# One recurrence, four stages a step: undivided oscillator stages and a loop body of ten chunks

## The chip, the core and the metric

The program runs on one core of one Trainium2 chip. Its time is the device time of one execution in microseconds (us). The kernel before takes 6552.28 us, the median of 3 runs (6550.01 to 6560.67).

An engine in this text is one of PE (TensorE: matmuls; PEld is its loading of weights), DVE (VectorE), ACT (ScalarE), POOL (GpSimd) and SP (SyncE). Each follows its own instruction stream in order; semaphores order them against each other.

## The reference, cut to what matters

`x` is 4 x 512 x 512 (batch, time, width). Four layers follow each other, each added to `x`. The first two are recurrences over the 512 time steps, and the change touches these alone:

```python
def _derivative(q, p, drive, coupling, bias):
    i_couple = jnp.tanh(q) @ coupling.T
    dq = q - q ** 3 / 3.0 - p + drive + i_couple + bias
    dp = EPSILON * (q + ALPHA - BETA * p)
    return (dq, dp)
...
dq1, dp1 = _derivative(q, p, drive, coupling, bias)
dq2, dp2 = _derivative(q + 0.5 * DT * dq1, p + 0.5 * DT * dp1, drive, coupling, bias)
dq3, dp3 = _derivative(q + 0.5 * DT * dq2, p + 0.5 * DT * dp2, drive, coupling, bias)
dq4, dp4 = _derivative(q + DT * dq3, p + DT * dp3, drive, coupling, bias)
...
gi = x @ W_ih + b_ih
gh = h @ W_hh + b_hh
r = jax.nn.sigmoid(i_r + h_r)
z = jax.nn.sigmoid(i_z + h_z)
n = jnp.tanh(i_n + r * h_n)
h_new = (1.0 - z) * n + z * h
```

The first piece is an oscillator, integrated with four stages a time step; the state `q` is clipped to +-20 after each step. The second is a GRU cell, whose input is `x` plus the oscillator's output. Layers 3 and 4 are attention blocks with a normalisation that is modulated by a condition (layer 4 has an MLP too); they run after the recurrences and are not changed.

## The kernel before, in words

**One loop, two recurrences.** `recurrence` runs both recurrences together. Time is cut into chunks of 8 steps (`CH`). In a step the oscillator is at time t and the GRU at t - 17, so that its input is there. Chunk 0 has the oscillator alone, chunk 1 adds the input product of the GRU (`pe_gates_in`), chunks 2 to 63 have everything, and the last two have the GRU alone. `chunks` issues them on each engine: chunks 0 and 1 and the last two as plain code, chunks 2 to 63 as a loop `eng.Fori(2, NCH)` whose body is one chunk, so 62 passes with 61 jumps back. Each of PE, ACT, POOL and DVE has this loop in its own stream.

**Numbers.** The state is held transposed, 128 partitions x 16 columns (4 blocks `k` of the width x 4 batches). Weights and operands are split into a high and a low part in 16 bits. A product of the oscillator is 16 matmuls of `coupling_lo` with the high part of the tanh (`pe_low`, L165) and 16 matmuls of `coupling_hi` with both parts (`pe_high`, L187).

**A stage of the oscillator, before.** It is worked in two halves of 8 columns. DVE adds up three terms for the half (`add_up`, L436: two from the product and one, `PRE`, without it). ACT takes the tanh of the half into 16 bits (L266). After both halves ACT takes the tanh of all 16 columns in 32 bits (L270) and the square (L274); DVE subtracts for the low part (`tanh_low`, L414), makes the cube (L420) and `PRE` (L428). PE starts `pe_low` when the first half's tanh is there, and needs the second for its last 8 matmuls; `pe_high` waits for `tanh_low`. Each half of a product signals `mm_done`, each half of a sum `q_ready`.

**What lies around it.** After the products of stages 0, 1 and 2 PE takes 32, 36 and 28 of the GRU's 96 matmuls (`GRU_AFTER`, L198), and after stage 3 18 matmuls of the input product (L210). DVE and ACT have the GRU's elementwise work woven in by hand: in stage 3 DVE makes `s1`, `s2` (L379, L383), waits for ACT's sigmoid (`rz`, L282), makes `m1` and `m2` (L387, L390); in stage 0 of the next step ACT takes the candidate's tanh (`gru_candidate`, `nn`, L236), which DVE multiplies (`on`, L359) ahead of its `tanh_low`; then come the new GRU state and its parts (`h_parts`, L363 and L367), for which the GRU's first matmul waits. After stage 3 DVE clips the state (L472). POOL works on the terms that are linear in the state (L290, L293 in each stage; `p_state` L329 and L300, L304 after DVE's `p_new`, L460).

What orders this is the order in which each engine's code is written, and the semaphores.

Of the kernel before, what the change touches and what calls it, by code (L numbers as in the profile page):

```python
# [13 lines left out]
LAG = 2 * CH  # L14
NCH = T // CH
G3 = 3 * K
WSCALE = 256.0
# [54 lines left out]
def recurrence(nc, ctx, sems, phase_block, XT, q0, coupling, bias0, w_ih, w_hh, b_ih, b_hh, hn_bias, x, later):  # L72
# [68 lines left out]
    def kcols(tile, a, b):  # L141
        return tile[:, a * B:b * B]
# [9 lines left out]
    PRE = OSC[:, 512:1024].rearrange("p (h x) -> p h x", h=2)[:, :, 0:HC]  # L152
    TERMS = [OSC[:, 768 * h:768 * (h + 1)].rearrange("p (t x) -> p x t", t=3)[:, 0:HC, :] for h in range(2)]

# [5 lines left out]
    def pe_low(z, s):  # L160
        c, prev = sets[z], sets[1 - z]

        def mm(m, k, start):
            h, col = m // HB, m % HB * B
            nc.tensor.matmul(OUT[h][:, 0, col:col + B], C[1][:, k, m * P:(m + 1) * P], TX[s % 2][:, k, 0:B],  # L165
                             start=start, stop=False, skip_group_check=True)

        nc.tensor.wait_ge(c["hi_ready"], 2 * s + 1)
        for h in range(2):
            if h == 1:  # L170
                nc.tensor.wait_ge(*((c["q_ready"], 2 * s) if s else (prev["q_ready"], 8)))
            for k in range(*half[0]):
                for m in range(*half[h]):
                    mm(m, k, k == 0 and m == half[h][0])
        nc.tensor.wait_ge(c["hi_ready"], 2 * s + 2)
        for k in range(*half[1]):
            for m in range(K):
                mm(m, k, False)

    def pe_high(z, s):  # L180
        c = sets[z]
        nc.tensor.wait_ge(c["lo_ready"], s + 1)
        for h in range(2):
            for m in range(*half[h]):
                for k in range(K):
# [3 lines left out]
                                         stop=(m == half[h][1] - 1 and k == K - 1), skip_group_check=True)  # L189
            r.then_inc(c["mm_done"], 1)  # L190

# [58 lines left out]
    def act_step(z, t, osc, gru, xs=None):  # L250
# [6 lines left out]
        for s in range(4):  # L257
            if osc:
                q = Q[s][z] if s else RAW
                held = SUM[s - 1]  # L260
                for i, (a, b) in enumerate(half):
                    if s == 0:
                        nc.scalar.wait_ge(prev["q_ready"], 7 + i)
                    else:
                        nc.scalar.wait_ge(c["q_ready"], 2 * s - 1 + i)
                    nc.scalar.activation(TX[s % 2][:, a:b, 0:B], kcols(q, a, b).rearrange("p (k b) -> p k b", b=B),  # L266
                                         ACT.Tanh, scale=1 / held).then_inc(c["hi_ready"], 1)
                    if gru and s == 0 and i == 0:
                        gru_candidate(z)
                nc.scalar.activation(T32[:, :], q[:, :], ACT.Tanh, scale=1 / held).then_inc(c["t32_ready"], 1)  # L270
                if s == 0:

                    nc.scalar.wait_ge(prev["clipped"], 1)
                nc.scalar.activation(SQ[:, :], Q[s][z][:, :], ACT.Square,  # L274
                                     scale=(WSCALE / 3 / held ** 3) ** 0.5).then_inc(c["sq_ready"], 1)
                if s == 0:
                    nc.scalar.mul(QOUT[:, :], Q[0][z][:, :], 1 / held).then_inc(c["out_ready"], 1)
            if xs is not None and s < 3:
# [29 lines left out]
    def pool_step(z, t, osc, gru):  # L308
# [9 lines left out]
        if osc:  # L318
            if not (isinstance(t, int) and t == 0):
                pool_x1(z, t, QOUT)  # L320
            nc.gpsimd.wait_ge(c["q_ready"], 2)
            nc.gpsimd.wait_ge(c["lin"], 2)
            pool_add_part(z, 2, Q[1][z], 2)
            nc.gpsimd.wait_ge(c["q_ready"], 4)
            nc.gpsimd.wait_ge(c["lin"], 4)
# [67 lines left out]
    def dve_step(z, t, j, osc, gru, xs=None):  # L393
# [36 lines left out]

        def add_up(s, i):
            out = RAW if s == 3 else Q[s + 1][z]
            if i == 0:
                nc.vector.wait_ge(c["pre_ready"], s + 1)
            nc.vector.wait_ge(c["mm_done"], 2 * s + 1 + i)
            nc.vector.tensor_reduce(kcols(out, *half[i]), TERMS[i], AX.X, ALU.add).then_inc(c["q_ready"], 1)  # L436

        for s in range(4):
# [17 lines left out]
            else:  # L456

                nc.vector.wait_ge(c["lin"], 6)
                nc.vector.wait_ge(c["q_ready"], 6)
                stt(PNEW[:, :], Q[3][z][:, :], COEF_P, LIN[z][:, 4, :], ALU.mult, ALU.add).then_inc(c["p_new"], 1)  # L460
# [5 lines left out]
                gru_part(gates)  # L466
            add_up(s, 0)
            if s == 3:
                gru_part(gates)
            add_up(s, 1)  # L470
        nc.vector.wait_ge(c["q_ready"], 8)
        nc.vector.tensor_scalar(Q[0][1 - z][:, :], RAW[:, :], CLAMP * SUM[3], -CLAMP * SUM[3], ALU.min, ALU.max  # L472
# [7 lines left out]
    def chunks(eng, step):  # L480
# [5 lines left out]
        yield  # L486
        with eng.Fori(2, NCH) as c:
            chunk(c, True, True, True)
        chunk(NCH, False, True, True)
        chunk(NCH + 1, False, False, True)  # L490
# [41 lines left out]
    def _(dve):  # L532
# [9 lines left out]
        for n, (w, cols) in enumerate([(C, D), (WI, 3 * D), (WH, 3 * D)]):  # L542
# [3 lines left out]
            for k in range(K):  # L546
# [15 lines left out]
                                       ).then_inc(sets[1]["drive_ready"], 1)  # L562
        nc.vector.tensor_scalar(RAW[:, :], Q[0][1][:, :], SUM[3], None, ALU.mult).then_inc(sets[1]["q_ready"], 8)  # L563
        nc.vector.tensor_scalar(Q[0][0][:, :], Q[0][1][:, :], SUM[3], None, ALU.mult).then_inc(sets[1]["clipped"], 1)
# [1123 lines left out]
```

## Time and profile before

| | us |
|---|---|
| median of 3 runs | 6552.28 |
| the profiled execution, whole | 6592.32 |
| its span, from the first to the last instruction | 6590.5 |
| PE busy | 5654.1 (86% of the span) |
| PE weight loads busy | 4441.8 (67%) |
| DVE busy | 3883.8 (59%) |
| ACT busy | 2550.0 (39%) |
| POOL busy | 2323.5 (35%) |

The profiled execution is 40 us longer than the median of the timed runs. The recurrences take the stretch from about 64 us to about 4060 us; in it the granted clock of TensorE is 1.00. Matmuls are pipelined, so that the busy time of PE says little; the weight loads (PEld) of 128 x 128 follow each other at a steady distance where nothing holds them, and a gap between them with its releaser tells what PE waited for. "issue" as a releaser means that the engine waited for nothing that the profile shows. A row of a timeline gives the start in us, the duration in us, the engine, the line, the operation, what is written from what, the number of instructions merged in it, and in brackets the idle time ahead of it with what ended it. The line of the clip, L472, stands once in each step, and so the distances of its rows are the lengths of steps.

### The profile page before, as it was taken

Reading aid. Unit: us, or ns where it says so; the run is one execution under the profiler, and the core shown is the slowest. Engines: PE = TensorE matmul, PEld = TensorE weight load, DVE = VectorE, ACT = ScalarE, POOL = GpSimd, SP = SyncE. Lnnn points to the kernel's source line nnn. Section 1 sums busy time; section 2 is a strip of 40 time slices with the busy share of each in tenths; the row PEclk is TensorE's granted clock in tenths of the full one; section 3 lists DMA queues with packets and bytes.
Section 4 is the critical chain, followed back from the end, with each engine's and each line's share of the span. In section 5 each row is a group of like instructions: output and inputs, shape, how many; then the busy total and the mean of one; then the engine's idle time right before and its main releaser. Section 6 shows DMA issues by size and latency. Waiting matters only on the chain. (4 is left out here: it accounts for less than half of the span.)

```text
span 6590.5 us, 323755 instructions
## 1 busy us (share of the span) xinstructions
PE 5654.1 (86%) x135392; PEld 4441.8 (67%) x135392; DVE 3883.8 (59%) x18227; ACT 2550.0 (39%) x12703; POOL 2323.5 (35%) x7530
## 2 busy tenths in 40 slices
PE   4988988988988889889889887667776999999599
PEld 4888888888888888888888886222223555555244
DVE  5655656666656556556656554555653777777633
ACT  2434434444444344344434442333431555555311
POOL 3444444444444444444444442000001333333300
PEclk9999999999999999999999999788886999999799
DMA  2000000000000000000000000000001444443200
GB/s 111 5 4 5 4 4 4 5 4 5 4 5 4 4 5 4 4 4 4 5 4 4 5 4 3 20 20 12 11 17 58 81 84 80 84 84 66 69 13 13
DMA packets 329598, 153.03 MB, mean 23 GB/s; under 512 B 281136, under 2 KB 318000, under 8 KB 327216
## 3 DMA queue, kind: packets, MB, share of 16 engines
q1 hardware_dynamic: 328368, 133.41, 9.0%
q8 instruction: 1165, 19.09, 1.2%
q14 instruction: 65, 0.53, 0.0%
HBM read 49.46 MB, written 4.19 MB: 8 GB/s over the span
## 5 line engine op out<-in xcount | busy, mean ns | idle before, releaser
L165 PE MATMUL osc<-tanh_parts,coupling_lo 128*128 128x4 f16 x32768 | 1194.7, 166 | 401.5 <-issue 278.2
L165 PEld LDWEIGHTS osc<-tanh_parts,coupling_lo 128*128 128x128 f16 x32768 | 1048.1, 104 | 452.2 <-issue 359.8
L266 ACT ACTIVATE tanh_parts<-q 128x8 f16<-128x8 f32 x3072 | 527.5, 207 | 1897.6 <-DVE q L436 1897.3
L187 PE MATMUL osc<-tanh_parts,coupling_hi 128*128 128x8 f16 x32768 | 1194.6, 168 | 54.4 <-issue 27.8
L187 PEld LDWEIGHTS osc<-tanh_parts,coupling_hi 128*128 128x128 f16 x32768 | 1044.6, 104 | 95.2 <-DVE tanh_parts L414 45.0
L436 DVE TENSOR_REDUCE q<-osc 128x8 f32<-128x24 f32 x3072 | 483.6, 182 | 829.1 <-PE osc L187 812.3
L198 PE MATMUL gates<-h_parts,w_hh_lo 128*128 128x8 f16 x24576 | 807.5, 168 | 36.6 <-DVE h_parts L367 35.5
L198 PE MATMUL gates<-h_parts,w_hh_hi 128*128 128x8 f16 x24576 | 807.9, 168 | 10.7 <-issue 9.0
L198 PEld LDWEIGHTS gates<-h_parts,w_hh_lo 128*128 128x128 f16 x24576 | 734.6, 104 | 38.9 <-DVE h_parts L367 37.0
L198 PEld LDWEIGHTS gates<-h_parts,w_hh_hi 128*128 128x128 f16 x24576 | 739.3, 104 | 15.0 <-issue 14.8
L290 POOL TENSOR_TENSOR linear_part<-q,coef 128x64 f32<-128x64 f32 (+2 forms) x1536 | 445.7, 290 | 852.2 <-DVE q L436 554.4
L414 DVE TENSOR_TENSOR tanh_parts<-tanh,tanh_parts 128x16 f16<-128x16 f32 x2048 | 457.6, 223 | 447.0 <-ACT tanh L270 393.6
L293 POOL TENSOR_TENSOR linear<-linear,linear_part 128x64 f32<-128x64 f32 (+2 forms) x1536 | 444.3, 289 | 120.2
L428 DVE TENSOR_TENSOR osc<-linear,cube 128x16 f32<-128x16 f32 x2048 | 449.1, 219 | 36.9 <-POOL linear L304 0.3
L420 DVE SCALAR_TENSOR_TENSOR cube<-sq,q 128x16 f32<-128x16 f32 x2048 | 431.8, 211 | 0.0
L274 ACT ACTIVATE sq<-q 128x16 f32<-128x16 f32 x2048 | 408.4, 199 | 0.0
L329 POOL TENSOR_SCALAR p_state<-p_new 128x16 f32<-128x16 f32 x512 | 102.2, 200 | 801.4 <-DVE p_new L460 801.4
L270 ACT ACTIVATE tanh<-q 128x16 f32<-128x16 f32 x1536 | 306.7, 200 | 0.0
L210 PE MATMUL gi<-x_lo,w_ih_hi 128*128 (+1 forms) x3072 | 275.7, 188 | 15.2 <-issue 7.7
L282 ACT ACTIVATE rz<-s 128x32 f32<-128x32 f32 x512 | 117.4, 229 | 431.4 <-DVE s L383 431.4
L266 ACT ACTIVATE tanh_parts<-q_raw 128x8 f16<-128x8 f32 x1024 | 204.4, 201 | 138.1 <-DVE q_raw L563 61.1
L1508 DVE TENSOR_REDUCE l_negmax<-l_pa 128x1 f32<-128x512 f32 x256 | 173.8, 691 | 140.2 <-PE l_pa L1360 139.8
(243 smaller groups left out, 10319.4 us busy)
## 6 DMA issues: line engine op xcount, KB each, us to landing
l_w_head<-in_qkv_w SPq DMA_DIRECT2D x48, 256.0 KB, 3.5
l_stage<-in_w SPq DMA_DIRECT2D x8, 1024.0 KB, 5.3
l_q_stack<-l_more_prob SPq DMA_DIRECT2D x192, 32.0 KB, 1.8
l_k_stack<-l_more_prob SPq DMA_DIRECT2D x192, 32.0 KB, 1.9
l_ada_w<-in_ada_w SPq DMA_DIRECT2D x1, 6144.0 KB, 17.3
x_time_major<-in_x SPq DMA_DIRECT2D x1, 4096.0 KB, 12.4
l_w_head<-in_out_w SPq DMA_DIRECT2D x16, 256.0 KB, 4.6
l_probT<-l_prob_parts SPq DMA_TRANSPOSE x256, 3.1
```

The source lines that it names most:

```text
L165: nc.tensor.matmul(OUT[h][:, 0, col:col + B], C[1][:, k, m * P:(m + 1) * P], TX[s % 2][:, k, 0:B], start=start, stop=False, skip_group_che ...
L187: r = nc.tensor.matmul(OUT[h][:, :, col:col + B], C[0][:, k, m * P:(m + 1) * P], TX[s % 2][:, k, :].rearrange("p (t b) -> p t b", t=2), st ...
L198: r = nc.tensor.matmul(PG[:, m * 8:m * 8 + 8], WH[w][:, k, m * P:(m + 1) * P], HX[:, k, :], start=(n == 0), stop=(n == len(gru_list) - 1), ...
L266: nc.scalar.activation(TX[s % 2][:, a:b, 0:B], kcols(q, a, b).rearrange("p (k b) -> p k b", b=B), ACT.Tanh, scale=1 / held).then_inc(c["hi ...
L270: nc.scalar.activation(T32[:, :], q[:, :], ACT.Tanh, scale=1 / held).then_inc(c["t32_ready"], 1)
L274: nc.scalar.activation(SQ[:, :], Q[s][z][:, :], ACT.Square, scale=(WSCALE / 3 / held ** 3) ** 0.5).then_inc(c["sq_ready"], 1)
L290: nc.gpsimd.tensor_tensor(PART[:, first:5, :], wide(q[:, :]), COEF[n][:, first:5, :], ALU.mult).then_inc(sets[z]["lin"], 1)
L293: nc.gpsimd.tensor_tensor(LIN[z][:, first:5, :], LIN[z][:, first:5, :], PART[:, first:5, :], ALU.add).then_inc(sets[z]["lin"], 1)
L414: nc.vector.tensor_tensor(TX[s % 2][:, :, B:2 * B], T32[:, :].rearrange("p (k b) -> p k b", b=B), TX[s % 2][:, :, 0:B], ALU.subtract).then ...
L420: stt(CUBE[:, :], SQ[:, :], rate, Q[s][z][:, :], ALU.subtract, ALU.mult).then_inc(c["cube_done"], 1)
L428: nc.vector.tensor_tensor(PRE, LIN[z][:, s, :].rearrange("p (h x) -> p h x", h=2), halves(CUBE), ALU.subtract).then_inc(c["pre_ready"], 1)
L436: nc.vector.tensor_reduce(kcols(out, *half[i]), TERMS[i], AX.X, ALU.add).then_inc(c["q_ready"], 1)
```

## The change

Two things change, both in `recurrence`.

1. The stages of the oscillator are no longer in halves. `add_up` is one reduction of 16 columns, the tanh in 16 bits is one activation of 16 columns, `pe_low` has one wait and then its 16 matmuls, `pe_high` signals once. In stage 0 ACT's `gru_candidate`, which stood between the two half tanhs, stands behind the square.
2. Chunks 2 and 3 become plain code, and the loop over the other 60 chunks has a body of ten chunks: 6 passes with 5 jumps back.

```diff
+PEEL, BODY = 4, 10
...
-    TERMS = [OSC[:, 768 * h:768 * (h + 1)].rearrange("p (t x) -> p x t", t=3)[:, 0:HC, :] for h in range(2)]
+    TERMS = OSC[:, :].rearrange("p (h t x) -> p h x t", h=2, t=3)[:, :, 0:HC, :]
...
-        nc.tensor.wait_ge(c["hi_ready"], 2 * s + 1)
-        for h in range(2):
-            if h == 1:
-                nc.tensor.wait_ge(*((c["q_ready"], 2 * s) if s else (prev["q_ready"], 8)))
-            for k in range(*half[0]):
-                for m in range(*half[h]):
-                    mm(m, k, k == 0 and m == half[h][0])
-        nc.tensor.wait_ge(c["hi_ready"], 2 * s + 2)
-        for k in range(*half[1]):
+        nc.tensor.wait_ge(c["hi_ready"], s + 1)
+        for k in range(K):
             for m in range(K):
-                mm(m, k, False)
+                mm(m, k, k == 0 and m % HB == 0)
...
-            r.then_inc(c["mm_done"], 1)
+        r.then_inc(c["mm_done"], 1)
...
-                for i, (a, b) in enumerate(half):
-                    if s == 0:
-                        nc.scalar.wait_ge(prev["q_ready"], 7 + i)
-                    else:
-                        nc.scalar.wait_ge(c["q_ready"], 2 * s - 1 + i)
-                    nc.scalar.activation(TX[s % 2][:, a:b, 0:B], kcols(q, a, b).rearrange("p (k b) -> p k b", b=B),
-                                         ACT.Tanh, scale=1 / held).then_inc(c["hi_ready"], 1)
-                    if gru and s == 0 and i == 0:
-                        gru_candidate(z)
+                if s == 0:
+                    nc.scalar.wait_ge(prev["q_ready"], 4)
+                else:
+                    nc.scalar.wait_ge(c["q_ready"], s)
+                nc.scalar.activation(TX[s % 2][:, :, 0:B], q[:, :].rearrange("p (k b) -> p k b", b=B),
+                                     ACT.Tanh, scale=1 / held).then_inc(c["hi_ready"], 1)
...
                 if s == 0:
+                    if gru:
+                        gru_candidate(z)
...
-        def add_up(s, i):
+        def add_up(s):
             out = RAW if s == 3 else Q[s + 1][z]
-            if i == 0:
-                nc.vector.wait_ge(c["pre_ready"], s + 1)
-            nc.vector.wait_ge(c["mm_done"], 2 * s + 1 + i)
-            nc.vector.tensor_reduce(kcols(out, *half[i]), TERMS[i], AX.X, ALU.add).then_inc(c["q_ready"], 1)
+            nc.vector.wait_ge(c["pre_ready"], s + 1)
+            nc.vector.wait_ge(c["mm_done"], s + 1)
+            nc.vector.tensor_reduce(halves(out), TERMS, AX.X, ALU.add).then_inc(c["q_ready"], 1)
...
-            add_up(s, 0)
+            add_up(s)
             if s == 3:
                 gru_part(gates)
-            add_up(s, 1)
...
-        with eng.Fori(2, NCH) as c:
+        for c in range(2, PEEL):
             chunk(c, True, True, True)
+        with eng.Fori(0, (NCH - PEEL) // BODY) as n:
+            for c in range(BODY):
+                chunk(n * BODY + (PEEL + c), True, True, True)
```

The other lines of the diff set the counts of `q_ready` that POOL and DVE wait for to the new numbers.

On ACT, in the loop, from the sigmoid of one step to the square of stage 1 of the next, before (`q_raw` is the sum of stage 3, `tanh_parts` the 16-bit tanh, `tanh` the 32-bit one, `nn` the GRU's candidate):

```order
L282 ACTIVATE rz<-s 128x32
L284 ACTIVATE one_minus_z<-rz 128x16
L266 ACTIVATE tanh_parts<-q_raw 128x2x4
L236 ACTIVATE nn<-m 128x16
L266 ACTIVATE tanh_parts<-q_raw 128x2x4
L270 ACTIVATE tanh<-q_raw 128x16
L274 ACTIVATE sq<-q_1 128x16
L277 ACTIVATE q_out<-q_1 128x16
```

The same place on ACT now:

```order
L275 ACTIVATE rz<-s 128x32
L277 ACTIVATE one_minus_z<-rz 128x16
L259 ACTIVATE tanh_parts<-q_raw 128x4x4
L261 ACTIVATE tanh<-q_raw 128x16
L265 ACTIVATE sq<-q_1 128x16
L230 ACTIVATE nn<-m 128x16
L270 ACTIVATE q_out<-q_1 128x16
```

The two half tanhs became one, and `nn` moved from between them to behind the square, past the wait for the clip that the square has.

On DVE, from `m1` in stage 3 to `h_parts` in stage 0 of the next step, before:

```order
L387 TENSOR_TENSOR m<-rz,s 128x16
L436 TENSOR_REDUCE q_raw<-osc 128x8
L390 TENSOR_TENSOR m<-m,gi 128x16
L436 TENSOR_REDUCE q_raw<-osc 128x8
L472 TENSOR_SCALAR q_1<-q_raw 128x16
L441 ISA
L441 SCALAR_TENSOR_TENSOR drive<-x_time_major,biasq 128x16
L359 TENSOR_TENSOR on<-one_minus_z,nn 128x16
L414 TENSOR_TENSOR tanh_parts<-tanh,tanh_parts 128x4x4
L363 TENSOR_TENSOR h_parts<-on,zh 128x4x4
```

The same place on DVE now:

```order
L380 TENSOR_TENSOR m<-rz,s 128x16
L428 TENSOR_REDUCE q_raw<-osc 128x16
L383 TENSOR_TENSOR m<-m,gi 128x16
L463 TENSOR_SCALAR q_1<-q_raw 128x16
L433 ISA
L433 SCALAR_TENSOR_TENSOR drive<-x_time_major,biasq 128x16
L352 TENSOR_TENSOR on<-one_minus_z,nn 128x16
L407 TENSOR_TENSOR tanh_parts<-tanh,tanh_parts 128x4x4
L356 TENSOR_TENSOR h_parts<-on,zh 128x4x4
```

One reduction of 16 columns stands where the first of 8 stood; the second, behind `m2`, is gone. `on`, which needs `nn`, still stands ahead of `tanh_low`.

On PE, the end of a chunk in the loop, before:

```order
L187 MATMUL osc<-tanh_parts,coupling_hi 128x2x4 x16
L210 MATMUL gi<-x_lo,w_ih_hi 128x32 x2
L210 MATMUL gi<-x_hi,w_ih_lo 128x32 x4
L210 MATMUL gi<-x_hi,w_ih_hi 128x32 x4
L210 MATMUL gi<-x_lo,w_ih_hi 128x32 x4
L210 MATMUL gi<-x_hi,w_ih_lo 128x32 x4
L487 REGISTER_ALU
L487 COMPARE_AND_BRANCH
```

The end of a chunk within the new body, on PE:

```order
L181 MATMUL osc<-tanh_parts,coupling_hi 128x2x4 x16
L204 MATMUL gi<-x_lo,w_ih_hi 128x32 x2
L204 MATMUL gi<-x_hi,w_ih_lo 128x32 x4
L204 MATMUL gi<-x_hi,w_ih_hi 128x32 x4
L204 MATMUL gi<-x_lo,w_ih_hi 128x32 x4
L204 MATMUL gi<-x_hi,w_ih_lo 128x32 x4
L166 MATMUL osc<-tanh_parts,coupling_lo 128x4 x16
```

The matmuls are the same; the branch between two chunks is gone, except behind every tenth.

## Rows read from the trace of the kernel before

**Rows 1.** Timeline of DVE: the clip L472, one row a step.
```profile
69.48 0.17 DVE L472 TENSOR_SCALAR q<-q_raw 128x16 f32<-128x16 f32 x1
...
157.78 0.17 DVE L472 TENSOR_SCALAR q<-q_raw 128x16 f32<-128x16 f32 x1
165.06 0.17 DVE L472 TENSOR_SCALAR q<-q_raw 128x16 f32<-128x16 f32 x1
...
214.58 0.17 DVE L472 TENSOR_SCALAR q<-q_raw 128x16 f32<-128x16 f32 x1
225.55 0.17 DVE L472 TENSOR_SCALAR q<-q_raw 128x16 f32<-128x16 f32 x1
...
4003.95 0.17 DVE L472 TENSOR_SCALAR q<-q_raw 128x16 f32<-128x16 f32 x1
```

**Rows 2.** Timeline of PEld: behind the loop's first jump back.
```profile
218.00 0.51 PEld L165 LDWEIGHTS osc<-tanh_parts,coupling_lo 128*128 128x128 f16 x16 [3.61 <-issue]
...
220.89 0.13 PEld L165 LDWEIGHTS osc<-tanh_parts,coupling_lo 128*128 128x128 f16 x2 [0.72 <-issue]
```

**Rows 3.** Waits of PEld, 66 to 215 us: waiter, releaser, total, times, longest.
```profile
PEld osc L165 <- ACT tanh_parts L266: 26.7, 61, 0.6
```

**Rows 4.** Waits of PEld, 217 to 4000 us.
```profile
PEld osc L165 <- issue: 296.1, 199, 3.9
```

**Rows 5.** DMA queues, 158 to 215 us: packets, MB, share.
```profile
q8 instruction: 16, 0.26, 2.0%
q14 instruction: 5, 0.04, 0.2%
```

**Rows 6.** DMA queues, 217 to 4000 us (the only queue).
```profile
q8 instruction: 1035, 16.96, 1.9%
```

**Rows 7.** Reductions, grouped by line: count, busy us, mean ns, idle before.
```profile
L436 DVE TENSOR_REDUCE q<-osc 128x8 f32<-128x24 f32 x3072 | 483.6, 182 | 829.1 <-PE osc L187 812.3 <-issue 0.2
...
L1508 DVE TENSOR_REDUCE l_negmax<-l_pa 128x1 f32<-128x512 f32 x256 | 173.8, 691 | 140.2 <-PE l_pa L1360 139.8
```

**Rows 8.** Timeline of all engines, one step in the loop: stages 2 to 3.
```profile
2005.76 0.18 DVE L460 SCALAR_TENSOR_TENSOR p_new<-q,linear 128x16 f32<-128x16 f32 x1
...
2006.31 0.35 POOL L300 TENSOR_TENSOR linear<-p_state,coef 128x80 f32<-128x80 f32 x1
2006.37 0.33 DVE L428 TENSOR_TENSOR osc<-linear,cube 128x16 f32<-128x16 f32 x1
```

**Rows 9.** The same timeline, from the sum of stage 3 to the next GRU product.
```profile
2007.19 0.18 DVE L436 TENSOR_REDUCE q_raw<-osc 128x8 f32<-128x24 f32 x1
...
2007.40 0.17 DVE L436 TENSOR_REDUCE q_raw<-osc 128x8 f32<-128x24 f32 x1
...
2007.52 0.21 ACT L236 ACTIVATE nn<-m 128x16 f32<-128x16 f32 x1
...
2007.61 0.17 DVE L472 TENSOR_SCALAR q<-q_raw 128x16 f32<-128x16 f32 x1
...
2007.67 0.51 PEld L165 LDWEIGHTS osc<-tanh_parts,coupling_lo 128*128 128x128 f16 x16 [0.24 <-ACT tanh_parts L266]
...
2007.84 0.17 DVE L359 TENSOR_TENSOR on<-one_minus_z,nn 128x16 f32<-128x16 f32 x1
...
2007.93 0.32 POOL L290 TENSOR_TENSOR linear_part<-q,coef 128x64 f32<-128x64 f32 x1 [0.57 <-DVE q L472]
...
2007.97 0.31 DVE L414 TENSOR_TENSOR tanh_parts<-tanh,tanh_parts 128x16 f16<-128x16 f32 x1
...
2008.33 0.32 POOL L293 TENSOR_TENSOR linear<-linear,linear_part 128x64 f32<-128x64 f32 x1
2008.34 0.51 PEld L187 LDWEIGHTS osc<-tanh_parts,coupling_hi 128*128 128x128 f16 x16 [0.16 <-DVE tanh_parts L414]
...
2008.61 0.16 DVE L367 TENSOR_TENSOR h_parts<-h,h_parts 128x16 f16<-128x16 f32 x1
...
2008.82 0.93 PEld L198 LDWEIGHTS gates<-h_parts,w_hh_lo 128*128 128x128 f16 x32
```

More of the change, by code:

```diff
@@ L160, in pe_low @@
     def pe_low(z, s):
-        c, prev = sets[z], sets[1 - z]
+        c = sets[z]
         def mm(m, k, start):
@@ L320, in pool_step @@
                 pool_x1(z, t, QOUT)
-            nc.gpsimd.wait_ge(c["q_ready"], 2)
+            nc.gpsimd.wait_ge(c["q_ready"], 1)
             nc.gpsimd.wait_ge(c["lin"], 2)
             pool_add_part(z, 2, Q[1][z], 2)
-            nc.gpsimd.wait_ge(c["q_ready"], 4)
+            nc.gpsimd.wait_ge(c["q_ready"], 2)
             nc.gpsimd.wait_ge(c["lin"], 4)
@@ L458, in dve_step @@
                 nc.vector.wait_ge(c["lin"], 6)
-                nc.vector.wait_ge(c["q_ready"], 6)
+                nc.vector.wait_ge(c["q_ready"], 3)
                 stt(PNEW[:, :], Q[3][z][:, :], COEF_P, LIN[z][:, 4, :], ALU.mult, ALU.add).then_inc(c["p_new"], 1)
@@ L466, in dve_step @@
                 gru_part(gates)
-            add_up(s, 0)
+            add_up(s)
             if s == 3:
                 gru_part(gates)
-            add_up(s, 1)
-        nc.vector.wait_ge(c["q_ready"], 8)
+        nc.vector.wait_ge(c["q_ready"], 4)
         nc.vector.tensor_scalar(Q[0][1 - z][:, :], RAW[:, :], CLAMP * SUM[3], -CLAMP * SUM[3], ALU.min, ALU.max
@@ L562, in _ @@
                                        ).then_inc(sets[1]["drive_ready"], 1)
-        nc.vector.tensor_scalar(RAW[:, :], Q[0][1][:, :], SUM[3], None, ALU.mult).then_inc(sets[1]["q_ready"], 8)
+        nc.vector.tensor_scalar(RAW[:, :], Q[0][1][:, :], SUM[3], None, ALU.mult).then_inc(sets[1]["q_ready"], 4)
         nc.vector.tensor_scalar(Q[0][0][:, :], Q[0][1][:, :], SUM[3], None, ALU.mult).then_inc(sets[1]["clipped"], 1)
```

## The prediction

> **What bounds the kernel now.** I read the slices first (the recurrences fill the first 0.6 of the span and have TensorE at the full clock), then a timeline filtered to the clip, of which there is one a step. Its distances show the whole case. In chunks 0 and 1 a step takes (157.78 - 69.48) / 15 = 5.89 us. In the loop's first pass the first step takes 7.28 us and the next seven (214.58 - 165.06) / 7 = 7.07 us each, 56.80 us for the chunk. All later passes are longer: (4003.95 - 214.58) / 61 = 62.12 us on average [rows 1]. So each of the 61 jumps back costs 5.32 us, 325 us in all. The first pass has the same work, its first step's larger share for ACT included; only the jump is missing.
>
> The timeline of the weight loads shows what the jump costs: PE sits for 3.61 us, released by nothing the profile shows, and 2.9 us on for another 0.72 us [rows 2]. Before the first jump PE waits for ACT and DVE alone [rows 3]; after it "issue" leads with 296.1 us in 199 waits [rows 4], over three for each jump, so smaller waits follow the two big ones. The DMA queues say what is waited for. In the first pass q8 brings 16 packets of 16 KB and q14 5 of 8 KB [rows 5]; from then on q8 alone goes on, 1035 packets, some 17 a pass, and q14 brings nothing [rows 6]. I read this as PE's code being loaded anew in each pass, and the shorter code of DVE, ACT and POOL staying where it is. The Trainium skill says the same (Runtime: NRT & Kernel Launch, section Instruction fetch mechanics): prefetch is sequential, and a taken branch to a page that isn't held waits for a fetch. The trace agrees, with 3.61 us.
>
> Within a straight step PE is nearly full. It has two gaps: ahead of `pe_low` of stage 0 (0.24 us, for ACT's tanh) and ahead of its `pe_high` (0.16 us, for `tanh_low`) [rows 9]. From the GRU's matmuls in stage 0 to the input product the weight loads follow each other without a gap. So of the stages only the passage from stage 3 to stage 0 can set the time.
>
> **The change part by part.**
>
> *Jumps taken away.* 61 become 5. 56 x 5.32 = 298 us less.
>
> *The five that stay.* Each keeps its 5.32 us, which stands in the 325. It can cost more for two reasons. DVE, ACT and POOL now have ten times the code in the loop and will load it anew too. They would stall beside PE, for about the same 3.61 us; what is late is then DVE's work ahead of `pe_high`, some 0.4 us by the distance from `on` to `pe_high` (7.84 to 8.34) [rows 9]. At worst one of them has a second stall behind the first, as PE has, of up to 3.61 us. Also, of the 5.32 us only 4.33 are the two visible stalls; 0.99 lie in the next seven steps, 0.14 a step. If that goes on through the other 72 steps of the body, it is 10.2 us more. Bounds 0 and 13.8 us a jump; I take half of the 10.2 and 0.4, 5.5 us, 27 us in all. The skill's page speaks against the longer body here: it gives most engines room for 512 instructions, which the ten-chunk code of DVE, ACT and POOL exceeds. By it the loads of these three return with each jump, which is the 0.4 to 3.61 us just priced.
>
> *One sum in place of two.* A reduction costs 182 ns for 24 elements and 691 ns for 512 [rows 7], so 1.04 ns an element: 207 ns for 48, 25 ns more than the second half alone took, and the sum of both starts when that second half did. In stages 0 to 2 PE is busy with the GRU's matmuls and hides this. The sum of stage 2 has one way round that cover: `p_new` follows it, POOL's L300 follows that, and DVE's L428, which starts 0.06 us behind L300, takes 0.33 us, ending with L300 (6.66 and 6.70), where a DVE operation of 16 columns takes 0.18 [rows 8]. Behind L428 hang `s2`, the sigmoid, `m1` and the sum of stage 3. So 25 ns go through.
>
> *One tanh in stage 0.* Before, `pe_low` started at 7.67, 0.30 behind the end of the first half's sum (7.19 + 0.18) [rows 9]. Now that sum ends at 7.19 + 0.21 = 7.40, and `pe_low` starts at 7.70, with all of its operand there. That is hidden, since `pe_high` starts at 8.34 and `pe_low` takes 0.5.
>
> *`nn` behind the square.* This is the piece that can cost. The clip waits for the whole sum, which now ends at 7.40 and not at 7.57: it moves from 7.61 to 7.44. The square follows it at 7.65, `nn` 0.1 later, 7.75 to 7.96 (before 7.52 to 7.73), and `on` at 8.00 (before 7.84). `tanh_low`, 0.13 behind `on`, starts at about 8.10 (before 7.97). But it took 0.31 us because it started just behind POOL's L290 (7.93) and ended with it; L290 follows the clip and moves to about 7.76 to 8.08, so `tanh_low` should take 0.17 as `on` does. It ends at about 8.27; before, 8.28. So `pe_high` stays. Behind it `h_parts` falls into POOL's L293 (now 8.15 to 8.47) and is held to about 8.50, and the last of the GRU's parts, before at 8.61, comes at about 8.63; the GRU's first matmul waits for it (8.61 + 0.16 to 8.82) [rows 9]. The skill has a rule for these stretched operations (SBUF — State Buffer, section Who interferes with whom): a DVE instruction with two SBUF inputs and a GpSimd instruction that reads SBUF block each other, the first to start wins. The trace agrees, with 0.31 and 0.33 us against 0.17 and 0.18.
>
> Sum for a step: 0.025 + 0.02 = 0.045 at most on this line, less where a gap absorbs one of them; I take 0.03. Bounds: if `tanh_low` is still held it ends at 8.41, 0.13 later, with the 25 ns +0.15; if L428 gets ahead of L300 in the changed order, it is 0.15 shorter and all behind it comes earlier, -0.15. 496 steps x 0.03 = 15 us; bounds -74 and +74.
>
> *Chunks 0 and 1.* Without GRU matmuls nothing covers the stages. Each pays the 25 ns, and `pe_low` can't use the first half early: 8 weight loads (0.51 us for 16) are 0.21 us at most. Bounds 0 and 4 x 0.24 us a step; I take half, 0.5 x 16 = 8 us.
>
> Sum: -298 + 27 + 15 + 8 = -248 us on the profiled execution's 6592.3. That execution stands 40 us above the median; I take the same difference off the median: 6552.3 - 248 = 6304.
>
> **The rivals.**
>
> *Code only just in time* (0.20). The small waits behind a jump show that PE's code can arrive late without a jump. With a stream of ever changing code for four engines they could run through all 496 steps: 0.14 x 496 = 69 us, of which 25 are counted: 6348. For it: 199 waits for 61 jumps. Against it: in the first pass, with q14's packets beside q8's, the steps stay at 7.07.
>
> *A shorter step* (0.11). L428 ahead of L300, or the earlier square and 32-bit tanh, take 0.12 off each step: 60 in place of +15 us, 6229. For it: a margin of 0.06 us. Against it: POOL's and DVE's rows move by the same 25 ns.
>
> *Slower: code of DVE, ACT and POOL stalls at each packet* (0.04). These three now load code all the time, by rows 5 5 packets of 8 KB a chunk. If each made its engine wait 3.61 us on the path, 62 x 5 x 3.61 = 1119 us, 7423 in all; it loses the gain from 248 / 310 = 0.8 us a packet on. Against it: five such packets in the first pass cost nothing there.
>
> *The change doesn't take the stall away* (0.03): were it a matter of the chunk's first step (the evacuation of the input product), it would stay, and 15 + 8 us come on top: 6575. Against it: that step's 7.28 us in the first pass.
>
> **How the numbers follow.** The forecast has 0.62 with its own range 6265 to 6345. The bounds of the terms reach from 6304 - 27 - 89 - 8 = 6180 to 6304 + 42 + 59 + 7 = 6412; all ends at once are unlikely, and with the first two rivals 8 in 10 lie within 6225 to 6370. Within 0.2%, about what a measurement can tell from no change, lies between 6539 and 6565, between the cases. Faster 0.94, same 0.01, slower 0.05.
>
> **What would show it.** Clips 7.05 to 7.15 us apart over whole bodies, with five steps of some 11 us and more; "issue" waits of PEld under 60 us in all up to the last clip; q14 busy through the loop; one reduction of about 207 ns a stage; `tanh_low` of stage 0 behind POOL's L290 at about 0.17 us. I am wrong in the jumps if stalls of 3 us appear more than five times, in the code stream if "issue" comes at every packet, and in the step if the distance inside a body leaves 6.95 to 7.22.

## The result and the profile after

The changed kernel took 6382.9 us (median of four runs, 6377.7 to 6386.3) beside 6551.8 us for the kernel before (four runs, 6550.0 to 6560.7). The ratio is 0.9739 with a 95% interval of 0.9722 to 0.9756: faster by 169 us, 2.6%. The forecast was 6304 us with a range of 6225 to 6370. The sign was right; the time came out 79 us above the forecast and 13 us above the range.

The page after shows the same picture by slices: the recurrences still fill the first 0.6 of the span, with a granted clock of 1.00 for TensorE up to the last clip, as before, and PE is still the busiest engine there. So the difference has to be read from the clip's distances, as before. This is the timeline of DVE filtered to the clip, now L463 (columns: start in us, duration, engine, line, operation and tiles).

```profile
70.09 0.17 DVE L463 TENSOR_SCALAR q<-q_raw 128x16 f32<-128x16 f32 x1
...
168.90 0.17 DVE L463 TENSOR_SCALAR q<-q_raw 128x16 f32<-128x16 f32 x1
176.09 0.17 DVE L463 TENSOR_SCALAR q<-q_raw 128x16 f32<-128x16 f32 x1
...
284.88 0.17 DVE L463 TENSOR_SCALAR q<-q_raw 128x16 f32<-128x16 f32 x1
...
864.03 0.17 DVE L463 TENSOR_SCALAR q<-q_raw 128x16 f32<-128x16 f32 x1
877.38 0.17 DVE L463 TENSOR_SCALAR q<-q_raw 128x16 f32<-128x16 f32 x1
...
3793.06 0.17 DVE L463 TENSOR_SCALAR q<-q_raw 128x16 f32<-128x16 f32 x1
```

Against the same view of before [rows 1] four things are to be seen.

- A step in straight code takes 176.09 - 168.90 = 7.19 us, where it took 7.07. The forecast was 7.10.
- The first body, 80 steps without a jump, takes 864.03 - 284.88 = 579.15 us. Eighty steps of 7.19 are 575.2, so 4.0 us a body go elsewhere.
- The five bodies that begin with a jump take (3793.06 - 864.03) / 5 = 585.81 us each, so a jump costs 6.66 us. The step behind the first one has 13.35 us (864.03 to 877.38). The 6.66 us are on top of the 4.0 us, which a body with a jump has too.
- In chunks 0 and 1 a step takes (168.90 - 70.09) / 15 = 6.59 us, where it took 5.89.

What a jump is now shows in the timeline of all engines behind the first one; the bracket is the idle time before the row and what ended it.

```profile
864.03 0.17 DVE L463 TENSOR_SCALAR q<-q_raw 128x16 f32<-128x16 f32 x1
867.73 0.22 ACT L259 ACTIVATE tanh_parts<-q_raw 128x16 f16<-128x16 f32 x1 [3.80 <-issue]
...
867.88 0.32 POOL L283 TENSOR_TENSOR linear_part<-q,coef 128x64 f32<-128x64 f32 x1 [3.91 <-issue]
...
868.10 0.17 DVE L433 SCALAR_TENSOR_TENSOR drive<-x_time_major,biasq 128x16 f32<-128x16 f32 x1 [3.89 <-issue]
...
868.52 0.51 PEld L166 LDWEIGHTS osc<-tanh_parts,coupling_lo 128*128 128x128 f16 x16 [4.55 <-ACT tanh_parts L259]
...
871.76 0.58 PEld L192 LDWEIGHTS gates<-h_parts,w_hh_lo 128*128 128x128 f16 x19 [1.95 <-issue]
```

Before, the long stand was PE's alone, 3.61 and 0.72 us behind the first jump [rows 2]. Now ACT, POOL and DVE stand for 3.80 to 3.91 us side by side, released by nothing that the profile shows; PE waits for ACT's tanh, and 3 us on PE has a second stall of 1.95 us. The other four jumps look alike: 3.31 to 4.53 us on these three engines and 1.70 to 1.81 us for PE's second stall. At the last of them PE's first stand, 4.60 us, is put down to "issue" and not to ACT, so PE still stands by itself too. The DMA queues say the same. From 285 to 3793 us (packets, MB, share):

```profile
q8 instruction: 922, 15.11, 1.8%
q14 instruction: 324, 2.65, 0.2%
```

The queue q14, which was silent behind the first pass [rows 6], now goes on through the loop. I read this as the longer code of these three engines no longer staying where it is. The room for 512 instructions that the Trainium skill gives most engines (Runtime: NRT & Kernel Launch, section Instruction fetch mechanics), weighed in the prediction, agrees with that. Inside the bodies the loading costs little. The waits of the weight loads from 284 to 3800 us (waiter, releaser, total us, times, longest) are:

```profile
PEld osc L166 <- ACT tanh_parts L259: 146.1, 407, 4.5
PEld gates L192 <- issue: 16.6, 33, 2.0
...
PEld osc L166 <- issue: 7.5, 10, 4.6
PEld gi L204 <- issue: 3.9, 18, 0.5
...
PEld osc L181 <- issue: 2.6, 10, 0.4
```

"issue" is down from 296.1 us in 199 waits ahead of `pe_low` alone [rows 4] to 30.6 us in 71 ahead of all four groups (16.6 + 7.5 + 3.9 + 2.6). The wait for ACT's tanh is now the leading one, 0.36 us on average (146.1 / 407), with the waits of up to 4.5 us behind the jumps in it. For the reductions the page's groups have (times | busy us, mean ns of one | idle time before them):

```profile
L428 DVE TENSOR_REDUCE q<-osc 128x16 f32<-128x48 f32 x1536 | 318.8, 208 | 786.0 <-PE osc L181 730.0
```

One of 208 ns stands where two of 182 ns stood [rows 7]; 207 was forecast.

Last, the passage that the prediction called the only one that can set the time, with the way into it from stage 2: the timeline of all engines in one step, from the product of stage 2 to the next GRU product.

```profile
2010.47 0.50 PEld L181 LDWEIGHTS osc<-tanh_parts,coupling_hi 128*128 128x128 f16 x16
...
2011.17 0.21 DVE L428 TENSOR_REDUCE q<-osc 128x16 f32<-128x48 f32 x1 [0.68 <-PE osc L181]
...
2012.04 0.36 POOL L293 TENSOR_TENSOR linear<-p_state,coef 128x80 f32<-128x80 f32 x1
2012.10 0.33 DVE L421 TENSOR_TENSOR osc<-linear,cube 128x16 f32<-128x16 f32 x1
...
2012.93 0.20 DVE L428 TENSOR_REDUCE q_raw<-osc 128x16 f32<-128x48 f32 x1
...
2013.48 0.32 POOL L283 TENSOR_TENSOR linear_part<-q,coef 128x64 f32<-128x64 f32 x1 [0.38 <-DVE q L463]
2013.50 0.20 ACT L230 ACTIVATE nn<-m 128x16 f32<-128x16 f32 x1
...
2013.73 0.17 DVE L352 TENSOR_TENSOR on<-one_minus_z,nn 128x16 f32<-128x16 f32 x1 [0.26 <-ACT nn L230]
2013.82 0.17 DVE L407 TENSOR_TENSOR tanh_parts<-tanh,tanh_parts 128x16 f16<-128x16 f32 x1
2013.88 0.32 POOL L286 TENSOR_TENSOR linear<-linear,linear_part 128x64 f32<-128x64 f32 x1
2014.00 0.23 DVE L356 TENSOR_TENSOR h_parts<-on,zh 128x16 f16<-128x16 f32 x1
...
2014.58 0.93 PEld L192 LDWEIGHTS gates<-h_parts,w_hh_lo 128*128 128x128 f16 x32
```

The product of stage 2 and its sum in the trace of before, in the step that rows 8 and 9 show (one row for both halves of the sum):

```profile
2004.84 0.50 PEld L187 LDWEIGHTS osc<-tanh_parts,coupling_hi 128*128 128x128 f16 x16
...
2005.32 0.33 DVE L436 TENSOR_REDUCE q<-osc 128x8 f32<-128x24 f32 x2 [0.56 <-PE osc L187]
```

From the sum of stage 3 to the GRU's first product it is 2014.58 - 2012.93 = 1.65 us; before, 2008.82 - 2007.19 = 1.63 [rows 9]. That half of the passage is as forecast. From the sum of stage 2 to that of stage 3, by `p_new`, POOL's L293 and the held L421 (0.33 us), it is 2012.93 - 2011.17 = 1.76 us. Before, the second half of the sum ends at 2005.32 + 0.33 = 2005.65 and takes 0.18, so it starts at 2005.47, and it is 2007.19 - 2005.47 = 1.72. The largest part lies ahead of both, from the weight loads of the product to its sum: 2011.17 - 2010.47 = 0.70 us, where before it was 2005.47 - 2004.84 = 0.63.

### The profile page after: what moved, and what is told of

Same layout as the page of the kernel before. It is cut to its first block and busy times, and to the rows that moved or that the text cites. A ratio compares the mean times of both kernels' runs of the same rounds, so it can differ in the third digit from the quotient of the medians.

```text
span 6379.7 us, 318955 instructions
## 1 busy us (share of the span) xinstructions
PE 5677.1 (89%) x135392; PEld 4457.3 (70%) x135392; DVE 3577.8 (56%) x16179; ACT 2300.0 (36%) x10655; POOL 2344.7 (37%) x7530
## 5 line engine op out<-in xcount | busy, mean ns | idle before, releaser
L166 PEld LDWEIGHTS osc<-tanh_parts,coupling_lo 128*128 128x128 f16 x32768 | 1034.1, 104 | 266.0 <-ACT tanh_parts L259 192.8
L181 PE MATMUL osc<-tanh_parts,coupling_hi 128*128 128x8 f16 x32768 | 1176.7, 168 | 15.4 <-DVE tanh_parts L407 2.5
L259 ACT ACTIVATE tanh_parts<-q 128x16 f16<-128x16 f32 x1536 | 332.1, 216 | 1916.1 <-DVE q L428 1916.1
L428 DVE TENSOR_REDUCE q<-osc 128x16 f32<-128x48 f32 x1536 | 318.8, 208 | 786.0 <-PE osc L181 730.0
L283 POOL TENSOR_TENSOR linear_part<-q,coef 128x64 f32<-128x64 f32 (+2 forms) x1536 | 450.0, 293 | 511.4 <-DVE q L428 284.0
L407 DVE TENSOR_TENSOR tanh_parts<-tanh,tanh_parts 128x16 f16<-128x16 f32 x2048 | 376.3, 184 | 454.3 <-ACT tanh L261 398.7
L286 POOL TENSOR_TENSOR linear<-linear,linear_part 128x64 f32<-128x64 f32 (+2 forms) x1536 | 447.2, 291 | 120.2
L421 DVE TENSOR_TENSOR osc<-linear,cube 128x16 f32<-128x16 f32 x2048 | 443.8, 217 | 41.3 <-DVE cube L413 3.0
L413 DVE SCALAR_TENSOR_TENSOR cube<-sq,q 128x16 f32<-128x16 f32 x2048 | 370.4, 181 | 0.0
L1502 DVE TENSOR_REDUCE l_negmax<-l_pa 128x1 f32<-128x512 f32 x256 | 173.7, 691 | 139.2 <-PE l_pa L1354 138.7
L999 DVE TENSOR_REDUCE l_negmax<-l_pa 128x1 f32<-128x512 f32 x256 | 164.9, 683 | 103.9 <-PE l_pa L757 102.5
```

The source lines that it names most:

```text
L181: r = nc.tensor.matmul(OUT[h][:, :, col:col + B], C[0][:, k, m * P:(m + 1) * P], TX[s % 2][:, k, :].rearrange("p (t b) -> p t b", t=2), st ...
L259: nc.scalar.activation(TX[s % 2][:, :, 0:B], q[:, :].rearrange("p (k b) -> p k b", b=B), ACT.Tanh, scale=1 / held).then_inc(c["hi_ready"], 1)
L283: nc.gpsimd.tensor_tensor(PART[:, first:5, :], wide(q[:, :]), COEF[n][:, first:5, :], ALU.mult).then_inc(sets[z]["lin"], 1)
L286: nc.gpsimd.tensor_tensor(LIN[z][:, first:5, :], LIN[z][:, first:5, :], PART[:, first:5, :], ALU.add).then_inc(sets[z]["lin"], 1)
L407: nc.vector.tensor_tensor(TX[s % 2][:, :, B:2 * B], T32[:, :].rearrange("p (k b) -> p k b", b=B), TX[s % 2][:, :, 0:B], ALU.subtract).then ...
L413: stt(CUBE[:, :], SQ[:, :], rate, Q[s][z][:, :], ALU.subtract, ALU.mult).then_inc(c["cube_done"], 1)
```

## The experiments

The runs stood on three chips, so a time is compared with others on the same chip, and across chips by the step's length (the median of the steps in the loop, where no other is named). The kernel before has its own median on each: 6542.4 us for the first four runs, 6609.6 for the next three and 6538.2 for the last four.

### Which part brings what: before again, the loop alone, the stages alone

The first run is the kernel before, unchanged. Theory A was that its profiled execution had stood out by chance.

> The kernel before, unchanged. The trace that the prediction was drawn from was of an execution 40 us above the median of the timed runs. Theory A (that one execution stood out by chance, in its code loads): a new profiled execution lies within 15 us of 6552 and its loop passes average about 61.5 us, not 62.1. Theory B (the profile itself lengthens this kernel): the profiled execution again lies about 40 us above the timed runs.

It took 6536.1 us, 0.9994 (0.9984 to 1.0003) of before. Its profiled execution took 6531.3 us, where the one of before took 6592.3. That is 5 us below its own median and not 40 above it, so theory B fell. For theory A it is 21 us from 6552, where 15 were allowed, on a chip where before itself is 10 us faster. The clips of its loop:

```profile
157.40 0.17 DVE L472 TENSOR_SCALAR q<-q_raw 128x16 f32<-128x16 f32 x1
...
214.18 0.17 DVE L472 TENSOR_SCALAR q<-q_raw 128x16 f32<-128x16 f32 x1
...
3946.30 0.17 DVE L472 TENSOR_SCALAR q<-q_raw 128x16 f32<-128x16 f32 x1
```

The first pass is as long as before (56.78 and 56.80 us). The later ones take (3946.30 - 214.18) / 61 = 61.18 us and not 62.12. So a jump cost 4.40 us here and not 5.32, and the 0.94 us make 57 of the 61 us between the two executions. The price of the prediction's biggest term came from an execution with dear jumps. The two big stands are the same in both (the longest wait is 3.9 us); what differs more are the small waits behind them. From 217 to 4000 us all "issue" waits of the weight loads in the recurrences come to 374.3 us in 460 waits there, and to 309.7 us in 290 in the control.

Next, before's stages in halves in the new loop:

```diff
+PEEL, BODY = 4, 10
-        with eng.Fori(2, NCH) as c:
+        for c in range(2, PEEL):
             chunk(c, True, True, True)
+        with eng.Fori(0, (NCH - PEEL) // BODY) as n:
+            for c in range(BODY):
+                chunk(n * BODY + (PEEL + c), True, True, True)
```

> Stages in halves as before, loop body of ten chunks. Theory (the jump carries the gain, the stages a loss): steps inside the body at 7.07 us, small late loads of code of about 0.045 us a step as in the changed kernel, jumps about 6.4 us; 6383 - 496 x 0.117 - 16 x 0.70 = 6314 us. Rival (the long body slows the steps by itself, whatever the stages): steps at 7.19 us and 6383 us or within 10 of it.

It took 6320.0 us, 0.9659 (0.9644 to 0.9674), with steps of 7.078 us inside the bodies, for example:

```profile
307.55 0.17 DVE L473 TENSOR_SCALAR q<-q_raw 128x16 f32<-128x16 f32 x1
314.62 0.17 DVE L473 TENSOR_SCALAR q<-q_raw 128x16 f32<-128x16 f32 x1
```

So the long body doesn't slow the steps. The other half of the change, the new stages in the old loop (the same lines of the diff left out), was run beside it:

> Undivided stages, loop body of one chunk as before. Theory (the stages cost 0.117 us a step in the loop and 0.70 us in chunks 0 and 1): 6552 + 58 + 11 = 6621 us, and steps of 7.19 us in the first pass. Rival (the longer body is what lengthens the steps): 7.07 us in the first pass and 6552 us plus the 11 of chunks 0 and 1 at most. If part of the 0.117 us hides behind code that is late anyway, the loss is smaller, 6590 us.

It took 6615.9 us, 1.0111 (1.0096 to 1.0126). So the loop brings 222 us and the stages lose 73.6. A step in its first pass, without a jump near, is the changed kernel's:

```profile
175.34 0.17 DVE L463 TENSOR_SCALAR q<-q_raw 128x16 f32<-128x16 f32 x1
182.53 0.17 DVE L463 TENSOR_SCALAR q<-q_raw 128x16 f32<-128x16 f32 x1
```

7.19 us in straight code, whatever the loop: the 0.12 us are the stages'. In this run alone, two of the eight steps of a pass take 7.35 and 7.37 us (medians), some 0.3 us a pass more; no run shows why.

### Where the 0.12 us are: the order of the two waits

The one sum waits for two semaphores, of POOL's and DVE's part (`pre_ready`) and of the product (`mm_done`). Before, the second half's reduction, on which the passage hangs, waited for the product alone. The programs as built list these waits:

```
before            L436 TENSOR_REDUCE q<-osc 128x8 [waits mm_done_1]
after             L428 TENSOR_REDUCE q<-osc 128x16 [waits mm_done_1,pre_ready_1]
waits swapped     L428 TENSOR_REDUCE q<-osc 128x16 [waits pre_ready_1,mm_done_1]
```

An instruction carries one of the two; the other stands ahead of it as a wait instruction of its own. In the changed kernel the one ahead is the wait for the product, which ends last. The traces agree: L427, the wait that is written second, stands in both as 2048 instructions of its own (21 ns each), one for each sum, and L427 is the wait for the product in the changed kernel and the one for `pre_ready` in the swapped one. The experiment swaps them:

```diff
-            nc.vector.wait_ge(c["pre_ready"], s + 1)
             nc.vector.wait_ge(c["mm_done"], s + 1)
+            nc.vector.wait_ge(c["pre_ready"], s + 1)
```

> The changed kernel, with the two waits ahead of the sum in the other order, so that the wait for the product is carried by the reduction itself and the wait for the third term stands as an instruction of its own. Theory (a wait that stands as an instruction of its own delays what follows by 0.064 us, and the single sum has put that on the path): the sum of stages 1 to 3 starts 0.04 and not 0.10 us behind the last matmul's end, steps shorten by about 0.065 us to 7.125, chunks 0 and 1 by 0.26 us a step: 6383 - 32 - 4 = 6347 us. Rival (the sum starts late because it reads all three banks of the product, or because the one signal comes at the end): nothing moves, 6383 us within 8.

It took 6346.6 us, 0.9698 (0.9685 to 0.9711), with this in the timeline of a step, between its two clips:

```profile
1230.87 0.17 DVE L463 TENSOR_SCALAR q<-q_raw 128x16 f32<-128x16 f32 x1
...
1235.38 0.50 PEld L181 LDWEIGHTS osc<-tanh_parts,coupling_hi 128*128 128x128 f16 x16
...
1236.01 0.21 DVE L428 TENSOR_REDUCE q<-osc 128x16 f32<-128x48 f32 x1 [0.67 <-PE osc L181]
...
1237.99 0.17 DVE L463 TENSOR_SCALAR q<-q_raw 128x16 f32<-128x16 f32 x1
```

From the product's weight loads to the sum it is 1236.01 - 1235.38 = 0.63 us, as before the change, where the changed kernel has 0.70; the step is 1237.99 - 1230.87 = 7.12 us. So of the 0.116 us that a step grew, 0.069 are the wait's place, and the rival (three banks read at once, one signal at the end) fell: both are as in the changed kernel here. In chunks 0 and 1, where nothing covers the stages, a step falls from 6.59 to 6.31 us: 0.27 us for four sums, 0.07 each. The rest, 0.047 us, is the 0.045 us that the prediction priced for the longer reduction and `h_parts`. The step falls into four stretches, here as medians in us over 420 steps of each trace (halves: the run with the loop alone):

| stretch | halves | changed | waits swapped |
|---|---|---|---|
| weight loads of `pe_high` in stage 2 to the (second) sum | 0.630 | 0.698 | 0.630 |
| to the (first) sum of stage 3 | 1.726 | 1.750 | 1.747 |
| to the GRU's first product | 1.626 | 1.649 | 1.651 |
| to `pe_high` of the next stage 2 | 3.095 | 3.093 | 3.093 |
| together | 7.077 | 7.190 | 7.121 |

The first row is the wait's place, the second the longer reduction (24 ns, forecast 25), the third `h_parts` (23 ns, forecast 20).

### Earlier `nn`: a theory that fell

Theory: what is left of the loss is `nn` behind the square, and `nn` directly behind the 16-bit tanh gives it back with interest.

```diff
                 nc.scalar.activation(TX[s % 2][:, :, 0:B], ..., ACT.Tanh, ...)
+                if gru and s == 0:
+                    gru_candidate(z)
...
-                    if gru:
-                        gru_candidate(z)
```

> The changed kernel, with the GRU's candidate moved from behind the square to directly behind the 16-bit tanh of stage 0. Theory (nn behind the square holds on, and with it tanh_low, pe_high and the GRU's first matmul): on starts 0.2 us earlier, pe_high follows pe_low almost without a gap (0.15 us earlier) and the GRU's first matmul comes 0.2 us earlier: steps of 6.99 to 7.04 us, 6383 - 496 x 0.15 to 0.2 = 6284 to 6309 us. Rival (the place of nn does not matter, what POOL holds decides): 6383 us within 10.

It took 6377.3 us (before on this chip 6609.6; 0.9649, 0.9633 to 0.9665) with steps of 7.196 us: no gain at all. The timeline from the sum of stage 3 shows why.

```profile
1429.00 0.20 DVE L428 TENSOR_REDUCE q_raw<-osc 128x16 f32<-128x48 f32 x1
...
1429.36 0.20 ACT L230 ACTIVATE nn<-m 128x16 f32<-128x16 f32 x1
...
1429.56 0.32 POOL L283 TENSOR_TENSOR linear_part<-q,coef 128x64 f32<-128x64 f32 x1 [0.38 <-DVE q L463]
...
1429.59 0.32 DVE L352 TENSOR_TENSOR on<-one_minus_z,nn 128x16 f32<-128x16 f32 x1
...
1429.96 0.32 POOL L286 TENSOR_TENSOR linear<-linear,linear_part 128x64 f32<-128x64 f32 x1
1430.01 0.29 DVE L356 TENSOR_TENSOR h_parts<-on,zh 128x16 f16<-128x16 f32 x1
...
1430.65 0.93 PEld L192 LDWEIGHTS gates<-h_parts,w_hh_lo 128*128 128x128 f16 x32
```

`nn` starts 0.36 us behind the sum instead of 0.57, and `on` starts 0.59 behind it instead of 0.80. But now `on` starts just behind POOL's L283 and ends with it (0.32 us), and `h_parts` ends with L286 (0.29). The GRU's first product comes 1430.65 - 1429.00 = 1.65 us behind the sum, as in the changed kernel. The 0.2 us went into POOL's holding of DVE. With both edits together the same showed:

> Both moves together: the reduction carries the wait for the product, and nn stands directly behind the 16-bit tanh. If they are two pieces of one path they add up: steps of 6.92 to 6.98 us, 6347 - 74 to 99 = 6248 to 6273 us, faster than the ten-chunk body with divided stages (6320). If one covers the other: no better than 6284.

It took 6346.0 us, 0.9599 (0.9583 to 0.9615), step 7.127: the swap's share alone.

### Fewer jumps still

`PEEL, BODY = 4, 30` on top of both edits leaves one jump.

> As the run with both moves, with a body of thirty chunks: 2 passes, one jump in place of five. Theory (a jump costs 6.2 us plus the late code behind it, about 6.5 us, and straight code costs the same however long): 26 us less than with ten chunks. Rival (code that is four times as long is loaded worse): less than 10 us, or a loss.

It took 6327.2 us, 0.9574 (0.9558 to 0.959), 19 us less than with ten chunks, where four jumps at 6.66 us are 27. Theory had 26 and its rival less than 10: the jumps are the main part, and the missing 8 us are not explained by a run.

### POOL out of the way

Theory after the miss: `nn` early is worth its 0.2 us once L283 and L286 don't stand beside `on` and `h_parts`. POOL's addition of `h`, which waits for DVE's `h`, is moved ahead of POOL's stage-0 parts, so that these start behind the GRU's part of DVE.

```diff
+        if gru:
+            nc.gpsimd.wait_ge(c["h_ready"], 1)
+            nc.gpsimd.tensor_tensor(at(t - LAG - 1), at(t - LAG - 1), H[z][:, :], ALU.add)...
         if osc:
...
-        if gru:
-            nc.gpsimd.wait_ge(c["h_ready"], 1)
-            nc.gpsimd.tensor_tensor(at(t - LAG - 1), at(t - LAG - 1), H[z][:, :], ALU.add)...
```

> The run with both moves (reduction carries the wait, nn early), and POOL does its addition of the GRU state, which waits for DVE's new state, ahead of its two operations on the linear terms in stage 0 and not behind them. Theory (POOL's two operations hold DVE's on and h_parts in stage 0 until they end, and that took back what the early nn gave): on and h_parts take 0.17 us and not 0.30, the GRU's first matmul comes about 1.44 us behind the start of the sum of stage 3 and not 1.65: steps of 6.92 us in place of 7.127, 99 us less than the run with both moves. Rival (the stretch of these two has nothing to do with POOL, or stage 0 is bound elsewhere): steps stay within 0.03 us of 7.127.

With both earlier edits it took 6223.6 us beside 6538.2 of before, 0.9524 (0.9508 to 0.954), step 6.87 us.

```profile
1196.60 0.20 DVE L428 TENSOR_REDUCE q_raw<-osc 128x16 f32<-128x48 f32 x1
...
1197.19 0.17 DVE L352 TENSOR_TENSOR on<-one_minus_z,nn 128x16 f32<-128x16 f32 x1
...
1197.47 0.17 DVE L356 TENSOR_TENSOR h_parts<-on,zh 128x16 f16<-128x16 f32 x1
...
1197.99 0.93 PEld L192 LDWEIGHTS gates<-h_parts,w_hh_lo 128*128 128x128 f16 x32
1198.11 0.32 POOL L283 TENSOR_TENSOR linear_part<-q,coef 128x64 f32<-128x64 f32 x1
```

`on` and `h_parts` take 0.17 us each, L283 starts 1.51 us behind the sum, and the product comes 1.39 behind it: 0.26 earlier, which is the step's gain (7.127 to 6.87). Is that POOL's move alone, or does it need the early `nn`? The same with `nn` behind the square:

> The same order on POOL, with nn behind the square as in the changed kernel (the reduction carries the wait). Theory: without POOL in the way the place of nn counts: on waits for nn, pe_high starts 1.11 us behind the start of the sum, the GRU's first matmul 1.59: steps of 7.06 us, so 0.14 us longer than with nn early, 70 us. Rival (nn's place never mattered): the same time as with nn early, within 10 us.

6309.1 us, 0.9653 (0.9637 to 0.9669), step 7.079.

```profile
1230.27 0.20 DVE L428 TENSOR_REDUCE q_raw<-osc 128x16 f32<-128x48 f32 x1
...
1231.87 0.93 PEld L192 LDWEIGHTS gates<-h_parts,w_hh_lo 128*128 128x128 f16 x32
```

The product comes 1.60 us behind the sum, 0.05 earlier than in the changed kernel. So POOL's move alone gives 0.042 us a step (7.121 to 7.079), the early `nn` alone nothing, both together 0.26. And in before's halves, which have `nn` early and no swap to need, with the loop of ten chunks:

> Stages in halves, body of ten chunks, the same order on POOL. The theory of POOL's hold says that divided stages gain from it too: tanh_low of stage 0 takes 0.17 and not 0.31 us, steps of 6.93 us in place of 7.08, 75 us less than halves with ten chunks alone (6320). Rival: no gain, 7.08 us.

6232.8 us, 0.9538 (0.9522 to 0.9554), step 6.893, against 7.078 without POOL's move; `tanh_low` takes 0.18 us and not 0.31 (medians). One sum and halves can't be told apart here: 9 us between them, with intervals that overlap. Last, the best of these with a body of 30:

> The first of these four with a body of thirty chunks. One jump for five: 19 to 26 us less than the same with ten chunks, and the fastest of all, about 6220 to 6230 us.

6209.7 us, 0.9498 (0.9482 to 0.9514): 14 us less where 19 to 26 were expected, and 5.0% below the kernel before, the fastest of all that ran.

## Why the prediction was right in sign and wrong in size

The terms of the sum, forecast and measured:

| term | forecast | measured | from |
|---|---|---|---|
| jumps taken away | -298 | -246 | 56 x 4.40, the control |
| the five that stay, late code | +27 | +35 | 5 x (6.66 - 4.40) + 6 bodies x 4.0 |
| a step | +15 | +58 | 496 x (7.190 - 7.074) |
| the longer first step of a pass | 0 | -12 | 62 x (7.07 - 7.27), the control |
| chunks 0 and 1 | +8 | +11 | 16 x (6.59 - 5.89) |
| sum | -248 | -154 | the profiled spans: 6379.7 - 6529.5 = -150 |

Two steps failed: the price of the jumps was carried over to a time that hadn't paid it, and the sum of a stage didn't start when the second half had.

- *Jumps taken away*: the mechanism was right, the loop alone brings 222 us. The size was off: 5.32 us came from one execution that took 40 us more than the median, and "I take the same difference off the median" then used it for the timed runs. In the control, whose profiled execution lies near its median, a jump cost 4.40 us, and 57 of the 61 us between the two executions lie in the passes behind the jumps. So the 40 us were most likely in the jumps too, and the same difference could not be taken off a time without them. At the control's price the term is 52 us too large.
- *The first step of a pass*: the prediction saw its 7.28 us and laid it to ACT's larger share in the first step of a chunk, which stays. But in the changed kernel that step is like the others (7.19 us, 168.90 to 176.09, in the plain code of chunk 2; the same in the median over the bodies), so about 0.2 us a pass went with the short loop. The forecast had nothing for it.
- *The five that stay*: right in kind (ACT, POOL and DVE stand side by side, PE's second stall is there, 4.0 us a body lie outside the jumps) and near in size.
- *One sum in place of two*: this step failed in its mechanism. That "the sum of both starts when that second half did" holds only if the reduction waits in the same way. It started 0.07 us later, because the wait for the product became an instruction of its own ahead of it. The 0.07 us went through on the way that the prediction had seen for its 25 ns, by `p_new`, L293 and L421: 496 x 0.069 = 34 us. Swapping the two waits gave them back. The price of the longer reduction itself, 25 ns, held (208 ns).
- *`nn` behind the square*: right row by row. `tanh_low` takes 0.17 us, `h_parts` is held by POOL (0.23), and the GRU's product moves 0.02. But its place was not neutral for what could be had: with POOL moved, `nn` behind the square costs 6309.1 - 6223.6 = 85 us.
- *Chunks 0 and 1*: near in sum, but in part for another reason. The prediction charged the longer reduction and the lost early `pe_low`; 0.27 of the 0.70 us are the four waits.
- Of the rivals none came: the small "issue" waits did not go on through the steps (30.6 us in all), q14's packets did not stall the engines inside the bodies, the stall did go with the jumps, and the step grew instead of shrinking. The 6383 us lie nearer to the 6348 of code only just in time than to the forecast, but for other reasons.
- Of the signs all came but the first: the clips are 7.19 us apart and not 7.05 to 7.15, inside the 6.95 to 7.22 at which the prediction gave itself up.

By the control's price the table has -154 us, and the timed runs have -169. The jump's price moves this sum most. With 5.32 us, from the execution that the prediction read, the same terms give -298 + 31 + 58 - 12 + 11 = -210 us, and the spans of the two executions differ by 6590.5 - 6379.7 = 211. An estimate for the timed runs takes that execution's 40 us out of its 61 jumps: 5.32 - 40 / 61 = 4.66 us, with which the terms give -261 + 34 + 58 - 12 + 11 = -170. So of the 79 us between forecast and time, some 41 are the carrying over to the median and some 38 the terms themselves, the step above all.

What stays open is why the price moves. The kernel before goes from 6538 to 6610 us over the chips, while kernels with five jumps hardly move: 6382.9 us for the changed kernel and 6377.3 with the early `nn`, 6346.6 and 6346.0 for the two runs with the swap on chips where before took 6542.4 and 6609.6. That fits a jump whose price differs and counts 61 times in the one and 5 times in the other; which part of it is the chip and which the execution, no run separates.

## What to carry to other kernels

Where one execution gives the price of a stall that repeats, check whether that execution's excess over the median is this very stall before multiplying. When two waits on one instruction replace one, look which of them the instruction carries, and let it be the one that ends last. An operation moved earlier pays only if nothing holds it there: look which GpSimd rows it will now start behind, and move those first.

## What the runs showed of the hardware that was not expected

- A wait of its own ahead of an instruction costs about 0.07 us where it ends last (0.70 against 0.63 us from product to sum; 0.27 us for four in chunks 0 and 1).
- In the loop of ten chunks ACT, DVE and POOL stand for about the same time at a jump (3.80, 3.89, 3.91 us at the first), side by side, and a jump costs 6.66 us; in the one-chunk loop, where q14 brings nothing and the long stand is PE's, it costs 4.40 (control) to 5.32. The price of a jump is not fixed for one program: those two figures are of the same kernel.
- A DVE operation moved earlier can meet the GpSimd operation ahead of the one that held it before: DVE operations of 0.17 us were 0.23, 0.29, 0.32 and 0.33 us long, each ending about 0.03 us behind the POOL row beside it (L356 at 2014.23 and L286 at 2014.20). The whole 0.2 us that `nn` was moved ahead went there; with POOL's two operations out of the way they came back (1.39 us from sum to product in place of 1.65).
